# Entering and leaving work in slot 3, a clamp on two tensors, two buffers of squares, copies in another place

**Profiler page.** The page is one execution under the profiler, slowest core; times in us unless marked ns, Lnnn a source line. Parts: engine busy times, 40 slices in busy tenths (PEclk is TensorE's granted clock), DMA queues, the critical chain, the costliest instruction groups (busy, mean ns, idle before and its releaser), DMA issues.

```text
span 2658.3 us, 66734 instructions
## 1 busy us (share of the span) xinstructions
PE 2483.4 (93%) x26888; PEld 1998.2 (75%) x26888; DVE 1975.8 (74%) x3384; ACT 1712.2 (64%) x4821; POOL 1178.1 (44%) x732
## 2 busy tenths in 40 slices
PE   6899999999779999999999999999868999999997
PEld 4677877777667777777777777777757777877775
DVE  7888878888667766777767776767677888888884
ACT  4677777777645555555555555555547777777775
POOL 7888778888520001000100000000088887877882
PEclk8999999999989999999999999999979999999999
DMA  5111111111200000000000000000001111111111
GB/s 134 33 31 32 30 35 32 33 29 35 53 1 1 1 2 2 1 1 2 1 2 1 2 1 2 1 2 1 1 15 33 34 33 29 37 32 34 45 37 27
DMA packets 73527, 57.42 MB, mean 22 GB/s; under 512 B 38877, under 2 KB 56073, under 8 KB 73225
## 3 DMA queue, kind: packets, MB, share of 16 engines
q1 hardware_dynamic: 73225, 53.18, 8.7%
HBM read 10.17 MB, written 2.10 MB: 5 GB/s over the span
## 4 chain that ended last, share of the span: by engine, by line
PE 77%; DVE 8%; ACT 7%; issue 4%; DMA 3%; POOL 1%; SPq 1%; POOLq 0%; DVEq 0%; ACTq 0%
PE ps_z L1022 11%; PE ps_qk L988 9%; PE ps_v L1007 7%; PE ps_z L344 5%; PE ps_w L1044 4%; PE ps_t L1007 4%; PE ps_s L321 4%; PE ps_qk L249 3%; DMA h<-y 3%; PE ps_z L295 3%; PE ps_v L249 3%; PE ps_t L361 3%; PE ps_w L1038 2%; PE ps_t L331 2%; PE ps_w L1053 2%
## 5 line engine op out<-in xcount | busy, mean ns | idle before, releaser
L861 POOL TENSOR_TENSOR rn<-ss,minus_half 128x16 f32<-128x16 f32 x128 | 377.4, 2949 | 88.3 <-DVE ss L707 80.1
L505 ACT ACTIVATE probs<-ps_s,nmax 128x128 f32<-128x128 f32 x1024 | 362.9, 380 | 42.8 <-DVE nmax L718 41.9
L1199 ACT COPY ca_pt<-ps_t 128x128 f32<-128x128 f32 (+3 forms) x384 | 163.6, 426 | 319.8 <-PE ps_t L1007 319.8
L855 POOL TENSOR_TENSOR t<-t 128x1024 f32<-128x1024 f32 x128 | 304.2, 2376 | 74.8 <-DVE t L695 72.6
L1022 PE MATMUL ps_z<-ca_pt,va 128*64 128x128 f32 x4608 | 308.1, 278 | 0.8 <-ACT ca_pt L1199 0.8
L1294 DVE COPY ca_pt<-ps_v 128x512 f32<-128x512 f32 (+3 forms) x384 | 237.1, 618 | 70.8 <-PE ps_v L1007 70.5
L988 PE MATMUL ps_qk<-qm 64*128 64x512 f32 (+2 forms) x1152 | 278.6, 367 | 3.5 <-ACT ca_p L1225 2.5
L647 POOL TENSOR_TENSOR ln_ve<-ln_mv,eps_t 128x4 f32<-128x4 f32 x16 | 3.3, 205 | 622.0 <-DVE ln_mv L631 622.0
L988 PE MATMUL ps_s<-qm 64*128 64x512 f32 (+2 forms) x1152 | 278.6, 367 | 0.0
L1022 PEld LDWEIGHTS ps_z<-ca_pt,va 128*64 128x64 f32 x4608 | 246.3, 136 | 42.3 <-issue 37.4
L1225 ACT ACTIVATE ca_p<-ps_qk,ca_nmax 128x128 f32<-128x128 f32 (+7 forms) x256 | 189.9, 742 | 103.0 <-DVE ca_nmax L1344 101.3
(11 more groups left out here) (210 smaller groups left out, 6830.8 us busy)
## 6 DMA issues: line engine op xcount, KB each, us to landing
v_mix<-v_cur SPq DMA_DIRECT2D x248, 128.0 KB, 2.3
h<-y SPq DMA_DIRECT2D x30, 128.0 KB
h<-y SPq DMA_DIRECT2D x30, 127.0 KB
result<-x SPq DMA_DIRECT2D x8, 256.0 KB, 2.6
x<-in_x_in SPq DMA_DIRECT2D x4, 448.0 KB, 7.7
cos_t<-in_rot_cos SPq DMA_DIRECT2D x2, 512.0 KB, 6.6
sin_t<-in_rot_sin SPq DMA_DIRECT2D x2, 512.0 KB, 8.0
u_t<-in_wqkv SPq DMA_DIRECT2D x3, 256.0 KB, 4.0
```

The costliest lines, as they stand in the source:

```text
L505: e = sc.activation(probs[:, h, :], ps_s[:, P * h:P * h + P], ACT.Exp, bias=nmax[:, v % 2, h:h + 1], accum_out=rsum[:, v % 2, h:h + 1])
L855: g.tensor_tensor(t1[:, s % 2, :, :, :], t1[:, s % 2, :, :, :], t2[:, :, :, :], ALU.add)\
L861: g.tensor_tensor(rn[:, :], ss[:, :], minus_half[:, :], ALU.pow).then_inc(S["powered"], 1)
L1199: sc.copy(ca_pt[:, i % 2, h, GROUP * g:k1, :], ps_t[:, 0:P * (k1 - GROUP * g)])\
```

**Starting point.**

| | before |
|---|---|
| median of 3 executions | 2658.26 us |
| the profiled execution, its own time | 2660.27 us |
| its span | 2658.3 us |
| TensorE (PE) busy | 2483.4 us, 93% |
| VectorE (DVE) busy | 1975.8 us, 74% |
| ScalarE (ACT) busy | 1712.2 us, 64% |
| GpSimd (POOL) busy | 1178.1 us, 44% |
| chain that ended last | PE 77%, DVE 8%, ACT 7%, issue 4%, DMA 3% |
| first gates of three neighbouring tiles start at | 434.31, 475.75 and 518.39 us: 41.4 us, then 42.6 us with a tile that leaves |

**Computes.**

```python
def _layer(x, wqkv, qs, ksc, wo, lg, lb, w1, b1, w2, b2):
    h = shift_token(x)                      # second half of the features from the token before
    q, k, v = split(h @ wqkv)               # 8 heads of 64
    q, k = l2norm(q) * qs, l2norm(k) * ksc
    q, k = rotary_xpos(q, k)
    x = x + local_attention(q, k, v) @ wo   # windows of 64, each sees itself and the one before
    h = layernorm(shift_token(x)) * lg + lb
    a, g = split(h @ w1 + b1)
    return x + (a * gelu(g)) @ w2 + b2

x = x + 0.5 * stack(layernorm(x))
x = x + causal_attention(layernorm(x))
x = x + 0.5 * stack(layernorm(x))
```

**Change tried.** The entering and leaving work moves from slot 1 to slot 3 (on VectorE and GpSimd), and the store of a leaving tile from slot 2 to slot 3. The statistics of a leaving tile stand behind the first gate. The clamp of the sums is a maximum with a constant tensor instead of a constant number. The squares have two buffers; the sum of the unit of slot 2 is taken in slot 3, behind the copy of queries. The small column copies of `place_tile` stand ahead of its wait, and ScalarE's copy of z_t in slot 2 ahead of the second half of the exponentials. In slot 0 `add_ffn` stands ahead of the clamp. The probabilities are turned in the order of the heads, and the values of the first four heads wait for the first half of the copies alone.

```diff
@@ -81,6 +81,7 @@
         half_ident = sb("half_ident", [P, 2, P], BF16)
         minus_half = sb("minus_half", [P, 2 * HEADS])
         eps_t = sb("eps_t", [P, T])
+        norm_floor = sb("norm_floor", [P, 2 * HEADS])
         spare = sb("spare", [P, 1])
         warm = sb("warm", [P, 2])
         stats = sb("stats", [P, B, 6])
@@ -103,7 +104,7 @@
         y = sb("y", [P, B, NT, P], at=local)
         h_hi = sb("h_hi", [P, 2, B, P + 4], F32R, at=local)
         h_lo = sb("h_lo", [P, 2, B, P + 4], F32R, at=local)
-        sq = sb("sq", [P, 2, HEADS, DH], at=local)
+        sq = sb("sq", [P, 2, 2, HEADS, DH], at=local)
         t1 = sb("t1", [P, 2, 2, HEADS, DH], at=local)
         t2 = sb("t2", [P, 2, HEADS, DH], at=local)
         ss = sb("ss", [P, 2 * HEADS], at=local)
@@ -328,7 +329,7 @@
                     pe.wait_ge(S["exp_done"], U + v + 1)
                     for g, dst, done in ((0, ps_t, "p_lo_turned"), (1, ps_w, "p_hi_turned")):
                         for j in range(GROUP):
-                            mm = pe.transpose(dst[:, P * j:P * j + P], probs[:, GROUP * g + j, :], ident[:])
+                            mm = pe.transpose(dst[:, P * j:P * j + P], probs[:, slot(GROUP * g + j), :], ident[:])
                         mm.then_inc(S[done], 1)
 
                 def values(v):
@@ -337,14 +338,14 @@
                     pe.wait_ge(S["v_ready"], U + v + 1)
                     pe.wait_ge(v_own[b], 16 * (N + m + 1))
                     wait(pe, v_prev[b], 16 * ((NT - 1) * p + m))
-                    pe.wait_ge(S["pt_lo"], U + v + 1)
-                    pe.wait_ge(S["pt_hi"], U + v + 1)
-                    for h in range(HEADS):
-                        for w in range(2):
-                            mm = pe.matmul(ps_z[W * w:W * w + W, DH * h:DH * h + DH],
-                                           probs_t[:, slot(h), W * w:W * w + W],
-                                           (v_mix, v_cur)[w][:, b, DH * h:DH * h + DH],
-                                           start=True, stop=True, skip_group_check=True)
+                    for half, ready in ((0, "pt_lo"), (1, "pt_hi")):
+                        pe.wait_ge(S[ready], U + v + 1)
+                        for h in range(GROUP * half, GROUP * half + GROUP):
+                            for w in range(2):
+                                mm = pe.matmul(ps_z[W * w:W * w + W, DH * h:DH * h + DH],
+                                               probs_t[:, h, W * w:W * w + W],
+                                               (v_mix, v_cur)[w][:, b, DH * h:DH * h + DH],
+                                               start=True, stop=True, skip_group_check=True)
                     mm.then_inc(S["z_made"], 1)
 
                 def turn_z(v):
@@ -453,17 +454,17 @@
 
             def place_tile(i):
 
-                act.wait_ge(S["turned_in"], N + i + 1)
                 wait(act, S["h_ready"], N + i)
                 par, src = i % 2, ps_w[:, :].rearrange("p (b t) -> p b t", b=B)
+                if i % T:
+                    for part in (h_lo, h_hi):
+                        sc.copy(part[W:P, par, :, 0], part[W:P, 1 - par, :, P])
+                act.wait_ge(S["turned_in"], N + i + 1)
+                if i % T == 0:
+                    for part in (h_lo, h_hi):
+                        sc.activation(part[W:P, par, :, 0], src[W:P, :, 0], ACT.Copy, scale=0.0)
                 sc.copy(h_hi[0:W, par, :, 0:P], src[0:W]).then_inc(S["h_hi"], 1)
-                sc.copy(h_hi[W:P, par, :, 1:P + 1], src[W:P])
-                for part in (h_lo, h_hi):
-                    if i % T:
-                        e = sc.copy(part[W:P, par, :, 0], part[W:P, 1 - par, :, P])
-                    else:
-                        e = sc.activation(part[W:P, par, :, 0], src[W:P, :, 0], ACT.Copy, scale=0.0)
-                e.then_inc(S["h_hi"], 1)
+                sc.copy(h_hi[W:P, par, :, 1:P + 1], src[W:P]).then_inc(S["h_hi"], 1)
 
             def split_rest():
                 act.wait_ge(const_loaded, CONSTS)
@@ -481,8 +482,8 @@
 
                 def square():
                     act.wait_ge(S["qk_made"], U + s + 1)
-                    wait(act, S["summed"], U + s)
-                    sc.activation(sq[:, :, :, :], ps_qk[:, :], ACT.Square).then_inc(S["squared"], 1)
+                    wait(act, S["summed"], U + s - 1)
+                    sc.activation(sq[:, s % 2, :, :, :], ps_qk[:, :], ACT.Square).then_inc(S["squared"], 1)
 
                 def k_out(v):
                     first = 2 * (v // B % 2)
@@ -557,6 +558,8 @@
                     hidden_out(i - 2)
                 if k == 2 and tile(i + 1):
                     place_tile(i + 1)
+                if k == 2 and unit(s - 3):
+                    z_out(s - 3)
                 if unit(s - 2):
                     exponentials(s - 2, 1)
                 if p == 0 and s == 3:
@@ -566,7 +569,7 @@
                     sc.activation(warm[:, 0:1], eps_t[:, 0:1], ACT.Gelu)
                     gelu(i - 2, 0)
                     gelu(i - 2, 1)
-                if unit(s - 3):
+                if k != 2 and unit(s - 3):
                     z_out(s - 3)
                 if wide:
                     gelu(i - 2, 2)
@@ -698,13 +701,15 @@
                             ALU.mult)
                     rot.then_inc(S["rot_sin"], 1)
 
-                def sum_squares():
+                def sum_squares(s):
                     dve.wait_ge(S["squared"], U + s + 1)
                     wait(dve, S["powered"], U + s)
-                    v.tensor_reduce(ss[:, :], sq[:, :, :, :].rearrange("p c h d -> p (c h) d"),
+                    v.tensor_reduce(ss[:, :], sq[:, s % 2, :, :, :].rearrange("p c h d -> p (c h) d"),
                                     AX.X, ALU.add).then_inc(S["summed"], 1)
+
+                def clamp(s):
                     dve.wait_ge(S["summed"], U + s + 1)
-                    v.tensor_scalar(ss[:, :], ss[:, :], NORM_FLOOR, None, ALU.max).then_inc(S["clamped"], 1)
+                    v.tensor_tensor(ss[:, :], ss[:, :], norm_floor[:, :], ALU.max).then_inc(S["clamped"], 1)
 
                 def add_attention(u):
                     m, b = u // B, u % B
@@ -771,6 +776,10 @@
                         for b in range(B):
                             st = v.bn_stats(ca_stat[:, b, t, :], x[:, b, t, :])
                         st.then_inc(S["ca_stats"], 1)
+
+                def leave_stats(m):
+                    t = into(m)
+                    if p == 0:
                         dve.wait_ge(S["ca_stats"], t + 1)
                         for b in range(B):
                             st = v.bn_aggr(ca_mv[:, b, t, :], ca_stat[:, b, t, :])
@@ -795,6 +804,9 @@
                     invert(s - 3)
                 if unit(s - 2):
                     q_out(s - 2)
+                if k == 3 and unit(s - 1):
+                    sum_squares(s - 1)
+                    clamp(s - 1)
                 if k == 0 and tile(i - 2):
                     hidden_stats(i - 2)
                 if unit(s):
@@ -811,8 +823,12 @@
                     hidden_rest(i - 2)
                 if k == 2 and tile(i + 1):
                     place_rest(i + 1)
-                if unit(s):
-                    sum_squares()
+                if unit(s) and k != 2:
+                    sum_squares(s)
+                if k == 0 and tile(i - 3):
+                    add_ffn(i - 3)
+                if unit(s) and k != 2:
+                    clamp(s)
                 if s == 0:
                     if p == 0:
                         dve.wait_ge(x_loaded, 16 * B)
@@ -821,19 +837,19 @@
                     make_masks(dve)
                 if p == 0 and s == 3:
                     split_w1(dve)
-                if k == 0 and tile(i - 3):
-                    add_ffn(i - 3)
                 if p == 0 and s == NU + 4:
                     heads_rest()
                 if p == 0 and s == NU + 5:
                     dve.wait_ge(S["wv_hi"], 1)
                     v.tensor_tensor(wv_lo[:, :], wv_raw, wv_hi[:, :], ALU.subtract).then_inc(S["wv_lo"], 1)
-                if k == 1 and i + 2 < T:
+                if k == 3 and i + 2 < T:
                     enter_stats(dve, p, i + 2)
-                if k == 1 and T <= i - 3 < NT - 1:
+                leaves = k == 3 and T <= i - 3 < NT - 1
+                if leaves:
                     finish_tile(i - 3)
                 if k == 0 and i - 3 == NT - 1:
                     finish_tile(i - 3)
+                    leave_stats(i - 3)
                 if p == 0 and s == 4:
                     split_wqkv(dve, 1)
                 if p == 0 and s == 5:
@@ -841,6 +857,10 @@
                 if k == 3 and tile(i - 2):
                     for j in range(HC):
                         gate(i - 2, j)
+                        if leaves and j == 0:
+                            leave_stats(i - 3)
+                elif leaves:
+                    leave_stats(i - 3)
 
 
         def pool_stack(pool, p):
@@ -897,9 +917,9 @@
```

(7 more changed lines are left out.)

**Effect.** The edit cost 0.87% of the run time.

| | before | after |
|---|---|---|
| median | 2659.82 us (2657.54 to 2661.87, 4 executions) | 2682.48 us (2682.07 to 2684.15, 4 executions) |
| ratio | | 1.0087, 95% interval 1.0069 to 1.0104: slower |
| span of the profiled execution | 2658.3 us | 2680.4 us |
| PE busy | 2483.4 us, 93% | 2478.6 us, 92% |
| DVE busy | 1975.8 us, 74% | 1971.4 us, 74% |

What follows compares the result with a forecast made beforehand. It took TensorE as nearly always busy, so only its short waits, or VectorE starving it, change the time. Terms -21 - 17 + 20 = -18 us, taken as -16, gave 2642 us, range 2618 to 2661.

Steps and rivals of the forecast that it cites:

- The copies begin 5 us late: Second run, leaving tiles: the store ahead of the h2 copies waits for the finished tile; VectorE idles about 6 us.
- TensorE's slack (narrow) hides 2: Second run: of VectorE's 6 us idle, TensorE's slack hides 2, so 4 us x 5 tiles = 20 us lost.
- The prediction's own way to a slower kernel: Late copies cost TensorE all 6 us in 5 tiles (30 us), savings give 15, so 2673 us; chance of slower 0.11.
- The scores of slot 3 start 0.9 us earlier: Slot 3: z_t before the exponentials and the sum behind the queries' copy; about 0.5 us per tile survives the gates.
- The entering and leaving work gives 17 us: Work moves into VectorE's idle 1.36 us ahead of the first gate; 0.8 us each in 12 entering, 9 leaving tiles.
- The gap of 0.12 us before the values goes: TensorE's issue gap goes in some slots, as values start on the first half of the copies: 0.2 us per tile.
- The clamp of the sums: On VectorE: the clamp's stretched executions lie beside slack, so changing it gives nothing.
- the savings forecast at 38 us: Whole kernel: 21 us from 0.7 us x 30 tiles, and 17 us from entering and leaving work.
- the loss forecast at 20 us: Second run: late h2 copies behind the leaving tile's store cost 4 us in each of 5 tiles.
- a forecast gain of 16 us: Whole kernel: the sum of -18 us, taken as -16 because small gains often collide; 2642 us, chance of faster 0.76.

**Why the prediction was wrong.**

The main cause of the slowdown is one wait in SyncE's queue. The store of a leaving tile was put ahead of the copies of h2 (the shifted rows from which VectorE takes the next hidden statistics), in the slot at whose end that tile is finished. So in five tiles of the second run the copies started some 6.5 us late (0.6 us behind the tile's first gate, where it had been 5.95 ahead), and each of those tiles took 6 to 9 us longer. With the store issued behind the copies and nothing else altered the kernel took 2638.99 us instead of 2682.48, and those tiles went back to 40.9 to 41.6 us from 49.3 to 50.7 (the last of the five to 30.4 from 37.1). In the kernel before, which took 2658.89 us beside these runs, moving the leaving work and its store alone made 2688.04 us, and moving only the store, with the tile finished early, 2663.82 us: it is the wait that counts and hardly the place.

Point by point, the prediction had said:

- The copies begin 5 us late and VectorE idles about 6 us in five tiles. This held, a little small: they began 6.5 us late, and VectorE waited for them 36.6 us in the five tiles together, 7.3 us each.
- "TensorE's slack (narrow) hides 2. That is 4 us x 5 tiles = 20 us." This is the step that failed first. The narrow projection (the last one of the feed-forward part) could hide nothing, because it stands behind the sums of values on TensorE, and these wait for VectorE's add, which empties their PSUM bank and stands behind the statistics that wait for the copies. In the tile looked at, TensorE idled 6.28 us; over the five tiles it waited 31.6 us for that add. What the clock costs afterwards stood in no term. The granted clock was 1.00 up to 2475 us, fell while TensorE idled, and was 0.50, the 1.2 GHz level, from 2476 to 2486 us, so that values and narrow projection took 6.8 us instead of 4.0. The Trainium skill describes such a fall in "TensorE: Matmul & The Clock Gate", section "HAM oscillation — how this bites in real kernels": in a loop of matmuls a wait for a DMA between two pieces of work made the array start the next piece at the low clock. The trace agrees, with work that started again at 2479.91 us at 0.50. In all the loss was 41 us in these tiles, not 20. The prediction's own way to a slower kernel (the copies cost TensorE all 6 us in five tiles, 30 us) had the wait right and also left out the clock. With the add put first the kernel took 2673.48 us: only 9 us came back, as the turn of z_n then waited 5.04 us and the clock fell again.
- The scores of slot 3 start 0.9 us earlier and 0.5 us of it survive. This failed as well. The copy of queries started 2.30 us after the start of the last split of slot 2 in both kernels, because a reciprocal ahead of it waits for the exponentials; that is the wait the prediction overlooked, and the copy of z_t, moved ahead of them, made them end 0.5 us later. Counted from the slot's first projection the scores started 0.3 us earlier (3.8 us behind it instead of 4.1). The sum behind the copy made the cosines 0.8 us later. An ordinary tile went from 41.5 to 41.3 us. With the store behind the copies and the sum of slot 2 put back in slot 2 as well, it took 40.5 us, and the kernel 2604.87 us: the moved sum cost 34 us. The 1 us that the other parts then gain per ordinary tile lies ahead of that split, where the prediction had only the gap before the values, 0.2 us; which part gives it stays open.
- The entering and leaving work gives 17 us in the idle 1.36 us ahead of the first gate, 0.8 us in each of 12 entering and 9 leaving tiles. An entering tile did go from 43.1 to 42.1 us, but only three tiles of each run have such work between two first gates. A leaving one of the first run took 42.5 us where it had taken 42.6, 43.1, 43.5 and 42.7 us, 0.5 us less on average and not 0.8. With the sum moved, VectorE was idle ahead of the gate for only 0.17 us. With the sum back both took 40.5 to 40.8 us, no longer than an ordinary tile, so the idea was sound and its room had been given away.
- The gap of 0.12 us before the values goes, in which TensorE waited for nothing that the profile shows. It did: in the tile looked at, the chain of the kernel with the store behind the copies goes from the projection of v straight to the values.
- The clamp of the sums, whose executions are stretched in places, gives nothing. It gave nothing; in slot 3 it even grew, from 0.40 to 1.94 us.

In sum, the savings forecast at 38 us were 20 us (2658.89 to 2638.99), and the loss forecast at 20 us was 43 us (2638.99 to 2682.48). With the smaller savings and the loss as forecast the kernel would have stayed at about 2658 us; what made it slower is the loss that was put at half its size. Both terms erred the same way, and together they turned a forecast gain of 16 us into a loss of 23.

**What to carry to other kernels.**

When work moves to a later slot, follow every in-order queue that waits for its result: what stands behind the waiting instruction there moves with it, here the copies for the next stage. Before counting slack on an engine that a wait will reach, look which of its instructions is the first to hang on the stalled engine, also through a buffer that has to be emptied, and price the clock for the time after. A reordering that brings an instruction forward gains nothing if the one in front of it waits for something else; then the work taken out of that wait only lengthens the rest.

**What the runs showed of the hardware.**

The clamp of 16 numbers per partition was stretched in its new form just as in the old. In each pair below, the first row is VectorE's clamp and the second GpSimd's add of two SBUF tensors. First in the kernel before (timeline), with a constant number:

```profile
473.99 0.40 DVE L707 TENSOR_SCALAR ss<-ss 128x16 f32<-128x16 f32 x1
...
471.96 2.39 POOL L855 TENSOR_TENSOR t<-t 128x1024 f32<-128x1024 f32 x1
```

Then in the changed one, with a constant tensor:

```profile
2463.99 1.95 DVE L712 TENSOR_TENSOR ss<-ss,norm_floor 128x16 f32<-128x16 f32 x1
...
2463.50 2.40 POOL L875 TENSOR_TENSOR t<-t 128x1024 f32<-128x1024 f32 x1
```

Both clamps end within 0.05 us of GpSimd's add (474.39 and 474.35 us, 2465.94 and 2465.90 us), while the same clamp takes 0.17 us elsewhere. So in these pairs a single add on GpSimd held up a tiny operation of VectorE until its own end, whichever of the two forms it had; that rests on the times alone, as no run took the add away. By the Trainium skill, "SBUF — State Buffer", section "SBUF: two separate sides", an operation of VectorE with two SBUF inputs takes the same exclusive lock as one in a two-port mode, against a GpSimd operation that reads SBUF; the trace agrees, with the 1.95 us of the clamp on two tensors. What sets the price is how early in GpSimd's add the clamp begins: with the sum moved it began 0.5 us into that add and took 1.95 us, with the sum back it began 1.7 us into it and took 0.70 us.
